# A new order for the prologue of a fused attention and expert block, with part of a convolution moved to TensorE

## The chip, the core and the metric

The kernel runs on one core of one Trainium2 chip. A core has five engines that run side by side and meet only at semaphores: TensorE (PE, with its weight loads shown as PEld), VectorE (DVE), ScalarE (ACT), GpSimd (POOL) and SyncE (SP), which here issues nearly all transfers (DMAs). The metric is the device time of one launch in microseconds. The kernel before took 808.38 us, the median of three runs (807.28 to 809.4).

## The reference

One image of 32 x 32 positions with 384 channels goes through two blocks, all in float32:

```python
# attention, on x normalised over its channels
qkv = x @ w_qkv.T + b_qkv                          # 12 heads of 32 channels
q, k, v = (layer_norm(dwconv3x3(a, w_pool)) * g + b for a in qkv)
attn = q @ k.T / sqrt(32) + rel_h + rel_w          # 1024 x 1024 per head
o = softmax(attn) @ v + q
x = x + o @ w_proj.T + b_proj
# nine experts, each token in its best expert and in expert 0
t = x + mix(expert_0(ln(x)), expert_best(ln(x)))   # 384 -> 1536 -> 384, exact gelu
```

`dwconv3x3` is a convolution of each channel by itself with nine taps; `rel_h` and `rel_w` add to each score a product of the query with a table row that depends on the distance of the two positions in height and in width.

## The kernel before, in words

Heads are done in three groups of four (4 x 32 channels fill 128 partitions), positions in eight tiles of 128. Each group has a *front*, which makes its q, k and v, and 32 *steps*, each of which makes scores of one head for two tiles of keys against half of the queries.

**The front of a group.** PE projects the tokens (`project_heads`, L841) into one of three PSUM banks that all small products share (`AUX`, handed out in the fixed order of the list `JOBS`). ACT writes the result into a padded image (`images`, L1207) and makes the first of nine taps (L1221); DVE adds the other eight (`convolve`, L1471). PE takes the mean over each head's channels away (`centered`, L850), ACT copies the result and its squares (L1187, L1188), DVE sums the squares and makes the inverse root (`statistics`, `inverse_root`), POOL multiplies the gain in (`gains`, L691), DVE multiplies by the root and adds the shift (`normalise`, L1514, L1517). For v the root is POOL's (`v_root`, L697) and DVE makes one product (L1511).

Scores are made of 16-bit pieces: a high half and what is left of it (`low`, L376). The relative terms come as products of q with the tables (L878, L880), are copied out by ACT (L1269), stored to DRAM, and loaded again *skewed* (L523, eight transfers), so that each query has its own row; ACT makes their high halves (L1191), DVE what is left. Rows of q and k are then turned by transposing transfers (L482, L491).

**Row maxima.** Softmax needs the maximum of each row of scores. PE makes a first, rough product (L898) and DVE reduces it (L1452), 64 of them per group: 32 for the first half of the queries *early*, before the group's steps, 32 for the second half *late*, in its first 16 steps.

**A step** is, on PE: four score products (L917), parts of the next group's front, row maxima, eight value or sum products (L934, L946). ACT makes the exponentials (L1332). `front_jobs` and `max_jobs` say by step number (`QKV_AT`, `CENTER_AT`, `QT_AT`, ...) which part of the next front and which maxima stand in a step; PE, ACT and DVE each run the same plan in order, so a part that isn't ready holds everything behind it on that engine.

**Before the first step** stands the *prologue*: load and normalise the tokens, turn them (L832), the tables and the one-hot columns that carry the relative terms into the scores (POOL L670 to L678, ACT L1245, L1246), and the whole front of group 0 with its 32 early maxima.

After the attention, POOL adds the output bias to the reloaded tokens (`bias`, L713), the output is projected, and the experts run.

## Time and profile before

| | |
|---|---|
| median of 3 runs | 808.38 us |
| profiled execution | 809.01 us, span 807.4 us |
| PE busy | 698.4 us (87%) |
| DVE busy | 552.5 us (68%) |
| ACT busy | 360.8 us (45%) |
| POOL busy | 91.3 us (11%) |
| granted TensorE clock, mean | 0.933 |

Busy times are sums over the whole span; a window of the span shows which engine is full there. In a timeline each row is one instruction or a run of equal ones (x is their number): start, time, engine, line, operation, what it writes and reads. A bracket behind a row is the idle time of that engine just before it, with what ended it. The clock is a share of full speed: 1.0 is 2.4 GHz and 0.5 is 1.2 GHz.

### The profile page before, as it was taken

The page shows a single profiled execution, that of the slowest core. Times are in us where ns is not written, and L with a number is a line of the kernel's source. Part 1 is how long each engine was busy: PE and PEld are TensorE (multiplying, and loading weights), DVE is VectorE, ACT ScalarE, POOL GpSimd, SP SyncE. Part 2 cuts the span into 40 slices and gives each one's busy share as a digit, 9 for nine tenths or more (in the row PEclk, how much of TensorE's full clock was granted, in tenths as well). Part 3 has the DMA queues.
Part 4 walks back from the last instruction along what each step waited for, and adds up shares of the span by engine and source line. Part 5 has one row for each costly group of instructions (what it writes and reads, how often), then busy time and mean ns, then how long its engine had stood idle before and what let it go on. Part 6 is the DMA issues. An engine that isn't in the chain of part 4 may idle for free. (4 is left out here: it accounts for less than half of the span.)

```text
span 807.4 us, 11384 instructions
## 1 busy us (share of the span) xinstructions
PE 698.4 (87%) x4144; PEld 393.5 (49%) x4144; DVE 552.5 (68%) x796; ACT 360.8 (45%) x647; POOL 91.3 (11%) x106
## 2 busy tenths in 40 slices
PE   4653388797999798879989898999999999999985
PEld 3252223442433342313223455645788888878862
DVE  4595889889879989987755176446166657566564
...
GB/s 122 16 30 122 167 20 13 47 99 141 7 53 27 27 119 171 55 34 243 60 154 1 1 88 1 62 370 136 16 333 347 364 354 372 364 346 373 301 127 166
DMA packets 109682, 118.06 MB, mean 146 GB/s; under 512 B 59389, under 2 KB 101897, under 8 KB 109513
## 3 DMA queue, kind: packets, MB, share of 16 engines
...
q14 instruction: 17, 0.14, 0.1%
...
## 5 line engine op out<-in xcount | busy, mean ns | idle before, releaser
L1332 ACT ACTIVATE prob_T<-S 128x512 f32<-128x512 f32 x192 | 104.8, 596 | 132.3 <-PE S L917 132.1
L1452 DVE TENSOR_REDUCE row_max<-AUX 128x1 f32<-128x512 f32 x192 | 124.9, 685 | 32.9 <-PE AUX L898 31.2
L898 PE MATMUL AUX<-stack_k,stack_q 128*128 128x512 f16 x192 | 75.2, 412 | 48.4 <-DVE row_max L1452 28.6
L917 PE MATMUL S<-stack_q,stack_k 128*128 128x512 f16 x384 | 103.2, 393 | 0.0
L1471 DVE SCALAR_TENSOR_TENSOR conv<-image,taps,conv 128x1024 f32<-128x1024 f32 x72 | 92.3, 1283 | 14.1 <-ACT conv L1221 12.5
L1577 DVE SCALAR_TENSOR_TENSOR w_lo<-stage,w_hi 128x1536 f16<-128x1536 f32 x48 | 81.9, 1754 | 19.2 <-ACT w_hi L1304 19.2
L1656 DVE TENSOR_SCALAR hh<-gelu 128x512 f16<-128x512 f32 x69 | 29.4, 425 | 84.0 <-ACT gelu L1388 72.7
L898 PEld LDWEIGHTS AUX<-stack_k,stack_q 128*128 128x128 f16 x192 | 19.0, 99 | 134.3 <-issue 60.7
L1024 PE MATMUL DEN<-w_hi,hh 128*128 128x384 f16 x204 | 66.5, 326 | 5.5 <-DVE w_lo L1577 2.4
L1304 ACT ACTIVATE w_hi<-stage 128x1536 f16<-128x1536 f32 x48 | 68.5, 1504 | 3.4 <-DMA stage<-in_L_ffn_W 3.3
L1024 PE MATMUL DEN<-w_lo,hh 128*128 128x384 f16 x204 | 66.5, 326 | 0.0
L1024 PE MATMUL DEN<-w_hi,hl 128*128 128x384 f16 x204 | 66.5, 326 | 0.0
L1103 PE MATMUL S<-sx_T,w 128*128 128x128 f32 x576 | 65.7, 275 | 0.2 <-ACT sx_T L1379 0.2
L1103 PEld LDWEIGHTS S<-sx_T,w 128*128 128x128 f32 x576 | 65.3, 192 | 0.8 <-ACT sx_T L1379 0.4
L917 PEld LDWEIGHTS S<-stack_q,stack_k 128*128 128x128 f16 x384 | 37.0, 100 | 51.5 <-issue 14.0
L934 PE MATMUL OT<-prob_T,v_sb 128*32 128x512 f32 x384 | 55.3, 652 | 0.0
L946 PE MATMUL DEN<-prob_T,ones 128*32 128x512 f32 x384 | 51.9, 616 | 0.0
L1657 DVE SCALAR_TENSOR_TENSOR hl<-gelu,hh 128x512 f16<-128x512 f32 x69 | 47.8, 692 | 2.4
L841 PE MATMUL AUX<-x_or_xn,w_T 128*128 128x512 f32 x108 | 48.9, 594 | 0.5 <-DVE row_max L1452 0.3
L1388 ACT ACTIVATE gelu<-S,b_s 128x128 f32<-128x128 f32 x96 | 27.3, 370 | 44.3 <-PE S L1103 40.8
L1103 PE MATMUL AUX<-sx_T,w 128*128 128x128 f32 x336 | 38.7, 275 | 0.0
L1103 PEld LDWEIGHTS AUX<-sx_T,w 128*128 128x128 f32 x336 | 38.1, 192 | 0.0
...
## 6 DMA issues: line engine op xcount, KB each, us to landing
...
```

The source lines that it names most:

```text
L841: mm = nc.tensor.matmul(bank[:, :], w_T[:, ty, k, :], xn_T[:, k, h * HALF:(h + 1) * HALF], start=(k == 0), stop=(k == KD - 1))
L898: nc.tensor.matmul(bank[:, :], stack_q1[p][:, r, t * P:(t + 1) * P], stack_k1[p][:, r, h * HALF:(h + 1) * HALF], start=True, stop=True).th ...
L917: mm = nc.tensor.matmul(S[:, u % SB, :], k[:, r, t * P:(t + 1) * P], q[:, r, h * HALF:(h + 1) * HALF], start=(k is not stack_k2), stop=(k ...
L934: mm = nc.tensor.matmul(OT[r * HD:(r + 1) * HD, :], v_sb[g % 2][:, t, r, :], prob_T[:, (GH * M + r) % PROBS, j, :], start=(t == 0), stop=( ...
L946: mm = nc.tensor.matmul(DEN[r * HD:(r + 1) * HD, :], ones32[:, :], prob_T[:, (GH * M + r) % PROBS, j, :], start=(t == 0), stop=(t == NT - ...
L1024: mm = nc.tensor.matmul(out, l, r, start=(first and n == 0), stop=(last and n == len(pairs) - 1))
L1103: mm = nc.tensor.matmul(slot_banks[b][f // FB][:, f % FB * P:(f % FB + 1) * P], w1[buf][:, k, f * P:(f + 1) * P], sx_T[:, b, k, :], start= ...
L1304: nc.scalar.activation(w2_hi[buf][:, j, :], stage[:, j, :], ACT.Copy, scale=W_SCALE).then_inc(w2_hi_split, 1)
L1332: nc.scalar.activation(prob_T[:, N % PROBS, j, :], S[:, u % SB, :], ACT.Exp).then_inc(probs_ready, 1)
L1452: nc.vector.tensor_reduce(row_max[:, r, t, h:h + 1], AUX[b][:, :], AX.X, ALU.max).then_inc(aux_done[b], 1)
L1471: ins = nc.vector.scalar_tensor_tensor(cv, shifted, taps[:, ty, k:k + 1], cv, ALU.mult, ALU.add)
L1577: nc.vector.scalar_tensor_tensor(to, src, W_SCALE, high, ALU.mult, ALU.subtract).then_inc(signal, 1)
```

## The change

The plan's step numbers move, group 1's front stands three steps later, and the front of group 0 is written out by hand for each engine. In order of the program:

- Tokens are normalised and turned in two halves; the first weight, the tap tables and the first half of the query image come between them, and DVE makes the query taps for rows 0 to 14 and 15 to 31 of the image apart. The weights are loaded ahead of the relative tables.
- POOL makes the one-hot columns first, then the centring matrix, then the tokens' inverse roots; the gains go in two halves.
- Of group 0's v taps ACT makes one, DVE two, and PE six as products of the shifted image with diagonal matrices (`v_taps`, `tap_diag`), added by DVE in two halves. Group 1 and 2 keep their nine.
- Of the eight skewed loads of group 0 four are issued by ACT. DVE makes one of the two high halves (a cast).
- Ahead of the first step stand the early maxima of heads 0 and 1 alone (16); those of heads 2 and 3 stand in steps 0 and 1, and SP turns the rows of the heads in that order. v's last product and the second half of group 1's query projection move into the steps as well.
- Late maxima of group 0 stand in steps 3 to 16, early ones of group 1 in steps 22 to 31. v's centring and its root move two steps back, the turning of q one step.
- The output bias is eight instructions in steps 3 to 10 of group 2, instead of one at its start.

```diff
-QKV_AT, CENTER_AT = (0, 2, 14), (5, 12, 22)
-EARLY_AT = (23, 25)
-QT_AT, REL_AT, REL_HI_AT, K_HI_AT = 8, (8, 9), (13, 14), 16
+QKV_AT, CENTER_AT = (0, 2, 16), (5, 12, 24)
+EARLY_AT = (23, 27)
+QT_AT, REL_AT, REL_HI_AT, K_HI_AT = 9, (9, 10), (14, 15), 16
 LATE_TO, EARLY_FROM = 16, 20
 PROJ_AT, TOKENS_AT = 21, 31
-CONV_CUT, V_AT = 4, 17
+CONV_CUT, V_CUT, V_AT = 4, 3, 17
 ROOT_STEPS = 3
-GAIN_AT, ROOT_AT = (5, 12), (24, 26)
+FIRST_ROWS = H // 2 - 1
+HEADS_FIRST = 2
+SHIFT = 3
+GAIN_AT, ROOT_AT = (5, 12), (26, 27)
 WEIGHTS_AT = (13, 14, 16, 22, 25, 26)
 OUT_LAST_AT = 3
+BIAS_AT = 3
...
-    first, last = (0, LATE_TO) if late else (EARLY_FROM, STEPS)
+    if late:
+        first, last = (SHIFT, LATE_TO + 1) if g == 0 else (0, LATE_TO)
+    else:
+        first, last = early_from(g), STEPS
...
+def first_maxima(r):
+
+    return [("max", r, th, 0) for th in range(NT)]
+
+
 def max_half(g, n, i):
 
     jobs = max_jobs(n, g, 1) + max_jobs(n, g + 1, 0)
+    if g == 0 and n < GH - HEADS_FIRST:
+        jobs = first_maxima(HEADS_FIRST + n)
     cut = (len(jobs) + 1) // 2
     return jobs[:cut] if i == 0 else jobs[cut:]
...
+        def load_relative(eng, i):
+
+            rows = skewed((NEAR + W - 1) * GH, 0, -GH) if i else skewed((RPT - 1) * GH, -GH, 0)
+            for a in range(RPT):
+                eng.dma_start(rel[a * W:(a + 1) * W, :, i * P:(i + 1) * P], rows[a]).then_inc(rel_landed, 16)
...
-                for i, rows in enumerate((skewed((RPT - 1) * GH, -GH, 0), skewed((NEAR + W - 1) * GH, 0, -GH))):
-                    for a in range(RPT):
-                        sp.dma_start(rel[a * W:(a + 1) * W, :, i * P:(i + 1) * P], rows[a]).then_inc(rel_landed, 16)
+                for i in range(2 if g > 1 else 1):
+                    load_relative(sp, i)
 
...
                     sp.wait_ge(scores_full, 2 * STEPS * (f - 1))
+                if f == 0:
+                    sp.wait_ge(k_hi_written, g)
+                    sp.wait_ge(one_hot_rows, 1)
+                    turn("k1", stack_k1[p], 0)
                 sp.wait_ge(q_lo_written, g)
+                if f == 1:
+                    turn_q2(0, 1, GH - 1)
                 sp.wait_ge(rel_hi_written, 2 * g)
-                for r in range(GH):
+                for r in range(GH if f else 1):
                     turn("q1", stack_q1[p], r)
+                if f == 0:
+                    turn("k1", stack_k1[p], 1)
+                    turn("q1", stack_q1[p], 1)
                 if f:
-                    turn_q2(f - 1, 1, GH - 1)
-                sp.wait_ge(k_hi_written, g)
-                sp.wait_ge(one_hot_rows, 1)
...
@@ -554,8 +605,10 @@
                 if f == 0:
                     for r in range(GH):
                         turn_k2(f, r)
-                    for r in range(GH):
                         turn_q2(f, 0, r)
+                        if r + 2 < GH:
+                            turn("k1", stack_k1[p], r + 2)
+                            turn("q1", stack_q1[p], r + 2)
...
             def gains(g, ty):
 
-                yv = cent[ty][:, :, :, :]
                 for h in range(2):
+                    yv = cent[ty][:, h * HT:(h + 1) * HT, :, :]
                     b, n = at(("center", ty, h, g))
                     pool.wait_ge(aux_done[b], n + 1)
-                pool.tensor_tensor(yv, yv, gain[:, ty, :, :].unsqueeze(1).to_broadcast([P, NT, GH, HD]), ALU.mult).then_inc(gain_done, 1)
+                    pool.tensor_tensor(yv, yv, gain[:, ty, :, :].unsqueeze(1).to_broadcast([P, HT, GH, HD]),
+                                       ALU.mult).then_inc(gain_done, 1)
 
             def v_root(g, h):
...
+            def bias(t):
+
+                if t == 0:
+                    pool.wait_ge(x_reloaded, 16)
+                pool.wait_ge(probs_ready, 2 * (STEPS * (NG - 1) + BIAS_AT + t))
+                pool.tensor_tensor(x[:, t, :], x[:, t, :], bp_row[:, :], ALU.add).then_inc(bias_added, 1)
```

The prologue of PE, ACT and DVE:

```diff
-                front(0, n)
-                for i in range(2):
-                    maxima(-1, n, i)
+            pe.wait_ge(consts, 1)
+            turn_input(0)
+            turn_weights(0, (0,))
+            pe.wait_ge(rel_loaded, N_REL)
+            pe.wait_ge(consts, 3)
+            tables(0)
+            project_heads(0, 0, 0)
+            turn_input(1)
+            project_heads(0, 1, 0)
+            turn_weights(0, (1,))
+            for h in range(2):
+                project_heads(1, h, 0)
+            pe.wait_ge(consts, 4)
+            for h in range(2):
+                centered(0, h, 0)
+            tables(1)
+            turn_weights(0, (2,))
+            pe.wait_ge(b1_loaded, 16)
+            bank, full = begin(("b1", 0, 0, 0))
+            nc.tensor.transpose(bank[:, 0:E * NF], b1_raw[:, :], ident[0:E * NF, 0:E * NF]).then_inc(full, 1)
+            for h in range(2):
+                project_heads(2, h, 0)
+            turn_queries(0)
+            for h in range(2):
+                relative(0, h)
+            for h in range(2):
+                centered(1, h, 0)
+            pe.wait_ge(first_taps, 3)
+            pe.wait_ge(diagonals, 1)
+            for h in range(2):
+                bank, full = begin(("v_taps", 0, h, 0))
+                for k in range(V_CUT, TAPS):
+                    y = k // 3 + h * H // 2
+                    mm = nc.tensor.matmul(bank[:, :].rearrange("p (y w) -> p y w", w=W), tap_diag[:, k - V_CUT, :],
+                                          image[0][:, y:y + H // 2, k % 3:k % 3 + W], start=(k == V_CUT), stop=(k == TAPS - 1))
+                mm.then_inc(full, 1)
+            row_maxima(first_maxima(0))
+            for h in range(2):
+                centered(2, h, 0)
+            turn_weights(1)
+            row_maxima(first_maxima(1)[:HT])
+            project_heads(0, 0, 1)
+            row_maxima(first_maxima(1)[HT:])
+
...
                     nc.scalar.activation(xh[h][:, k, :], AUX[b][:, :], ACT.Copy).then_inc(x2_hi, 1)
 
-            for n in range(STEPS):
-                front(0, n)
+            turned_input(0)
+            turned_weights(0, (0,))
+            act.wait_ge(table_zero, 1)
+            tables(0)
+            act.wait_ge(one_hots, 1)
+            one_hots_to(ts_k[0])
+            images(0, 0, 0)
+            turned_input(1)
+            one_hots_to(ts_k[1]).then_inc(one_hot_rows, 1)
+            images(0, 1, 0)
+            turned_weights(0, (1,))
+            for h in range(2):
+                images(1, h, 0)
+            for h in range(2):
+                centered(0, h, 0)
+            tables(1)
+            turned_weights(0, (2,))
+            bank, done = begin(("b1", 0, 0, 0))
+            nc.scalar.activation(b1_T[:, :], bank[:, 0:E * NF], ACT.Copy).then_inc(done, 1)
+            act.wait_ge(x_normed, NT)
+            for k in range(V_CUT, TAPS):
+                last = nc.scalar.activation(tap_diag[:, k - V_CUT, :], ident[:, :], ACT.Copy, scale=taps[:, 2, k:k + 1])
+            last.then_inc(diagonals, 1)
+            for h in range(2):
+                images(2, h, 0)
+            turned_queries(0)
+            relative(0, range(HT))
+            hi(ts_q1[:, :, :, 3 * HD:P], cent[0][:, :, :, :]).then_inc(q_hi_written, 1)
+            relative(0, range(HT, NT))
+            for h in range(2):
+                centered(1, h, 0)
+            hi(ts_q2[0][:, :, :, 0:HD], cent[0][:, :, :, :])
+            act.wait_ge(rel_stored, 16 * NT // 2)
+            load_relative(act, 1)
+            keys_hi(0)
+            act.wait_ge(rel_landed, 16 * 2 * RPT)
+            rel_hi(0, 0)
+            act.wait_ge(q_lo_written, 1)
+            for h in range(2):
+                centered(2, h, 0)
+            turned_weights(1)
+            images(0, 0, 1)
             for g in range(NG):
                 for n in range(STEPS):
...
+                convolve(2, g, 1, TAPS, shift_ + V_AT, shift_ + CENTER_AT[2])
 
                 for n in range(EARLY_FROM, STEPS):
                     maxima(g - 1, n + 1)
-                    if n == CENTER_AT[2] + 2:
+                    if n == shift_ + CENTER_AT[2] + 2:
                         statistics(2, g)
                         if g >= 2:
 
                             dve.wait_ge(pv_done, 2 * KP * (g - 1))
-                    if n == ROOT_AT[1] + 1:
+                    if n == shift_ + ROOT_AT[1] + 1:
                         normalise(2, g)
 
                     if g and OUT_AT <= n < OUT_AT + 4:
                         epilogue(2 * (g - 1), n - OUT_AT)
 
-            for g in range(NG):
+            convolve(0, 0, rows=(0, FIRST_ROWS))
+            convolve(0, 0, rows=(FIRST_ROWS, H))
+            convolve(1, 0, 1, CONV_CUT)
+            statistics(0, 0)
+            normalise(0, 0)
+            convolve(1, 0, CONV_CUT)
+            dve.wait_ge(q_hi_written, 1)
+            low(dve, ts_q1[:, :, :, 0:HD], cent[0][:, :, :, :], ts_q1[:, :, :, 3 * HD:P]).then_inc(q_lo_written, 1)
+            convolve(2, 0, 1, V_CUT)
+            statistics(1, 0)
+            normalise(1, 0)
+            dve.wait_ge(rel_landed, 16 * 2 * RPT)
+            nc.vector.tensor_copy(ts_q1[:, :, :, 2 * HD:3 * HD].rearrange("p r t c -> p t r c"),
+                                  rel[:, :, P:2 * P].rearrange("p t (j r) -> p t r j", r=GH)).then_inc(rel_hi_written, 1)
+            dve.wait_ge(k_hi_written, 1)
+            low(dve, ts_k[1][:, :, :, 0:HD], cent[1][:, :, :, :], ts_k[0][:, :, :, 0:HD]).then_inc(lo_written, 1)
+            for h in range(2):
+                b, n = at(("v_taps", 0, h, 0))
+                dve.wait_ge(aux_full[b], n + 1)
+                half = conv[0][:, h * HALF:(h + 1) * HALF]
+                nc.vector.tensor_tensor(half, AUX[b][:, :], half, ALU.add).then_inc(aux_done[b], 1)
+                dve.wait_ge(aux_done[b], n + 1)
+            dve.sem_inc(conv_done, 1)
+            dve.wait_ge(rel_hi_written, 2)
+            for c in range(2):
+                rel_low(dve, c, 0)
+            row_maxima(first_maxima(0))
+            row_maxima(first_maxima(1)[:HT])
+            statistics(2, 0)
+            row_maxima(first_maxima(1)[HT:])
+
```

What this does to the order of the instructions, at three places. POOL, from the clearing of the relative table (`table`) on, before:

```order
L651 MEMSET table 128x504
L654 TENSOR_TENSOR rstd<-var_eps,neg_half 128x8
L657 MEMSET center 128x128
L658 AFFINE_SELECT center<-center 128x128
L660 AFFINE_SELECT center<-center 128x128
L662 TENSOR_TENSOR center<-center,ident 128x128
L663 MEMSET ones 128x32
L664 CAST ident<-ident 128x128
L667 TENSOR_SCALAR gain<-gain 128x128
L668 TENSOR_SCALAR shift<-shift 128x128
L670 MEMSET eh 128x256
```

and now (four more rows, the first of the one-hot columns `eh` and `ew` and their clearing stand ahead of the first of these):

```order
L709 AFFINE_SELECT eh<-eh 128x256
L694 AFFINE_SELECT ew<-ew 128x32 x3
L713 AFFINE_SELECT ew<-ew 128x32
L717 MEMSET center 128x128
L718 AFFINE_SELECT center<-center 128x128
L720 AFFINE_SELECT center<-center 128x128
L722 TENSOR_TENSOR center<-center,ident 128x128
L723 MEMSET ones 128x32
L724 CAST ident<-ident 128x128
L730 TENSOR_TENSOR rstd<-var_eps,neg_half 128x4 x2
L733 TENSOR_SCALAR gain<-gain 128x128
```

The inverse roots of the tokens (`rstd`) stood right behind the table; now all one-hot selects and the centring matrix (`center`) stand ahead of them, and they are two of half the size.

PE, from the centring of v to the third set of score products (`S`), before (`AUX<-stack_k,stack_q` are row maxima, `AUX<-ident,rel_or_w` the next weights):

```order
L850 MATMUL AUX<-center,conv 128x128 x4
L810 MATMUL AUX<-ident,rel_or_w 128x128 x9
L898 MATMUL AUX<-stack_k,stack_q 128x512 x5
L841 MATMUL AUX<-x_or_xn,w_T 128x512 x3
L898 MATMUL AUX<-stack_k,stack_q 128x512 x3
L841 MATMUL AUX<-x_or_xn,w_T 128x512 x3
L898 MATMUL AUX<-stack_k,stack_q 128x512 x16
L917 MATMUL S<-stack_q,stack_k 128x512 x4
L898 MATMUL AUX<-stack_k,stack_q 128x512 x2
L917 MATMUL S<-stack_q,stack_k 128x512 x4
L898 MATMUL AUX<-stack_k,stack_q 128x512 x2
L917 MATMUL S<-stack_q,stack_k 128x512 x4
```

and now, from the v products (`AUX<-image,x_first`):

```order
L1076 MATMUL AUX<-image,x_first 128x512 x12
L964 MATMUL AUX<-stack_k,stack_q 128x512 x8
L905 MATMUL AUX<-center,conv 128x128 x8
L868 MATMUL AUX<-ident,rel_or_w 128x128 x9
L964 MATMUL AUX<-stack_k,stack_q 128x512 x4
L896 MATMUL AUX<-x_or_xn,w_T 128x512 x3
L964 MATMUL AUX<-stack_k,stack_q 128x512 x4
L983 MATMUL S<-stack_q,stack_k 128x512 x4
L896 MATMUL AUX<-x_or_xn,w_T 128x512 x3
L964 MATMUL AUX<-stack_k,stack_q 128x512 x8
L983 MATMUL S<-stack_q,stack_k 128x512 x4
L964 MATMUL AUX<-stack_k,stack_q 128x512 x8
```

Of the 32 maxima ahead of the first score 16 stay, and they no longer stand around the projections; eight each stand behind the first and the second set of scores, the third and the fourth set follow at once behind these rows, and the twelve v products stand ahead of the first maximum.

DVE, from the shift of k into the row maxima, before (`ts_q<-rel_or_w` is what is left of the relative rows):

```order
L1517 TENSOR_TENSOR cent<-cent,shift 128x1024
L376 TENSOR_TENSOR ts_q<-rel_or_w,ts_q 128x8x4x32 x2
L376 TENSOR_TENSOR ts_k<-cent,ts_k 128x8x4x32
L1471 SCALAR_TENSOR_TENSOR conv<-image,taps,conv 128x1024 x7
L1452 TENSOR_REDUCE row_max<-AUX 128x1 x2
L1471 SCALAR_TENSOR_TENSOR conv<-image,taps,conv 128x1024
L1452 TENSOR_REDUCE row_max<-AUX 128x1 x6
```

and now:

```order
L1699 TENSOR_TENSOR cent<-cent,shift 128x1024
L1771 CAST ts_q<-rel_or_w 128x8x4x32
L421 TENSOR_TENSOR ts_k<-cent,ts_k 128x8x4x32
L1779 TENSOR_TENSOR conv<-AUX,conv 128x512 x2
L421 TENSOR_TENSOR ts_q<-rel_or_w,ts_q 128x8x4x32 x2
L1632 TENSOR_REDUCE row_max<-AUX 128x1 x8
L1639 TENSOR_REDUCE row_max<-row_max 128x4
L1640 TENSOR_SCALAR ts_q<-row_max 128x4
L1632 TENSOR_REDUCE row_max<-AUX 128x1 x4
```

Eight taps of v went from here: two stand earlier, six are PE's, and two additions came (`conv<-AUX,conv`).

## Rows read from the trace of the kernel before

**Rows 1.** Windows cut at each group's first score (busy us, instructions, clock, DMA)
```profile
0.00:120.46 120.46, 63.05 (x221) 37.06 (x222) 83.85 (x126) 43.36 (x79) 27.65 (x36) 0.79 0.35 80
120.46:240.47 120.01, 107.49 (x550) 42.97 (x549) 102.79 (x149) 63.37 (x106) 10.87 (x4) 0.94 0.29 60
240.47:365.26 124.79, 107.84 (x561) 40.31 (x560) 113.67 (x152) 60.89 (x102) 17.50 (x5) 0.90 0.33 74
365.26:807.40 442.14, 420.04 (x2815) 273.16 (x2813) 252.16 (x370) 193.16 (x360) 35.24 (x61) 0.98 0.58 208
```

**Rows 2.** Timeline of PE in group 0 (start, us; in brackets idle before, releaser)
```profile
120.46 1.91 PE L917 MATMUL S<-stack_q,stack_k 128*128 128x512 f16 x4
130.14 1.03 PE L917 MATMUL S<-stack_q,stack_k 128*128 128x512 f16 x4
152.04 1.97 PE L868 MATMUL AUX<-ident,cent 128*128 128x128 f32 x8 [3.98 <-DVE cent L1517]
202.04 0.61 PE L898 MATMUL AUX<-stack_k,stack_q 128*128 128x512 f16 x1 [4.80 <-DVE row_max L1452]
```

**Rows 3.** Timeline of DVE, prologue and start of group 0
```profile
7.91 1.02 DVE L1424 BATCH_NORM_STATS2 bn<-x_first 128x6 f32<-128x384 f32 x2 [1.44 <-DMA x_first<-in_x]
13.52 3.21 DVE L1439 TENSOR_SCALAR normed_or_o<-x_first,mean_var,rstd 128x384 f32<-128x384 f32 x8
29.19 14.46 DVE L1471 SCALAR_TENSOR_TENSOR conv<-image,taps,conv 128x1024 f32<-128x1024 f32 x11 [12.46 <-ACT conv L1221]
50.86 1.22 DVE L1517 TENSOR_TENSOR cent<-cent,shift 128x1024 f32<-128x1024 f32 x1
70.27 1.22 DVE L1517 TENSOR_TENSOR cent<-cent,shift 128x1024 f32<-128x1024 f32 x1
74.98 1.98 DVE L376 TENSOR_TENSOR ts_q<-rel_or_w,ts_q 128x1024 f16<-128x1024 f32 x1 [3.49 <-ACT ts_q L1191]
91.58 1.29 DVE L1452 TENSOR_REDUCE row_max<-AUX 128x1 f32<-128x512 f32 x2
116.93 4.87 DVE L1452 TENSOR_REDUCE row_max<-AUX 128x1 f32<-128x512 f32 x8
122.11 2.60 DVE L1471 SCALAR_TENSOR_TENSOR conv<-image,taps,conv 128x1024 f32<-128x1024 f32 x2
```

**Rows 4.** Timeline of ACT (ScalarE), prologue
```profile
12.76 1.28 ACT L1168 ACT_TABLE_LOAD   x1 [12.76 <-PE AUX L822]
19.98 2.06 ACT L1176 ACTIVATE x_or_xn<-AUX 128x512 f32<-128x512 f32 x4 [0.26 <-PE AUX L832]
61.24 0.50 ACT L1269 ACTIVATE rel_or_w<-AUX 128x392 f32<-128x392 f32 x1 [0.17 <-PE AUX L880]
64.05 0.44 ACT L1245 ACTIVATE ts_k<-eh 128x256 f16<-128x256 f32 x1
68.64 0.42 ACT L1246 ACTIVATE ts_k<-ew 128x256 f16<-128x256 f32 x1
72.95 2.00 ACT L1191 ACTIVATE ts_q<-rel_or_w 128x1024 f16<-128x1024 f32 x1 [3.90 <-DMA rel_or_w<-rel_rows]
```

**Rows 5.** Timeline of POOL, start of the prologue
```profile
1.42 0.28 POOL L641 TENSOR_SCALAR_AFFINE_SELECT ident<-ident 128x128 f32<-128x128 f32 x1 [0.25 <-POOL ident L644]
33.61 3.63 POOL L641 TENSOR_SCALAR_AFFINE_SELECT ew<-ew 128x32 f32<-128x32 f32 x3
```

**Rows 6.** Timeline of SP's queue, the skewed loads of group 0
```profile
65.92 3.79 SPq L523 DMA_DIRECT2D rel_or_w<-rel_rows  x8
```

**Rows 7.** Timelines of POOL, DVE and PE at the bias, end of group 1
```profile
341.51 6.14 POOL L697 TENSOR_TENSOR head_rstd<-head_var,neg_half 128x16 f32<-128x16 f32 x2 [40.38 <-DVE head_var L1488]
347.61 6.68 POOL L713 TENSOR_TENSOR x_or_xn<-x_or_xn,bp_row 128x3072 f32<-128x3072 f32 x1
347.72 7.65 DVE L1511 TENSOR_TENSOR v_sb<-cent,head_rstd 128x1024 f32<-128x1024 f32 x1
356.12 0.59 PE L898 MATMUL AUX<-stack_k,stack_q 128*128 128x512 f16 x1 [5.57 <-DVE row_max L1452]
```

343 lines of the change are left out of this document (195 added, 148 removed).

## The prediction

> **What bounds the kernel now.** I read the windows cut at the first score of each group first. The prologue (0 to 120.46) has DVE busy for 84 us and PE for 63: neither is full. Group 0 (120.01 long) and group 1 (124.79) have PE busy 107.5 and 107.8, DVE 102.8 and 113.7: two nearly full engines that wait for each other. Group 2 and the experts, 442 us, are not touched but for the bias [rows 1]. Then the timeline of one engine at a time, with the idle time in front of each row. In the prologue the work hops: DVE stands 12.46 us before its first tap at 29.19 for ScalarE's image; ScalarE stands 3.90 for the skewed rows; DVE makes 32 row maxima, from 91.58 to 122, around which nothing else is left to do [rows 3, 4]. In the groups PE stands 3.98 for the query transpose and 4.80 for a maximum that DVE has not taken [rows 2]. In group 1 the bias lies across DVE [rows 7]. So a gain in the prologue is worth its full size only if group 0 then doesn't give it back; I follow the chain to the first score of group 1.
>
> The profiled execution took 809.0 (span 807.4 and 1.6 around it), 0.6 over the median of 808.4, which is nothing here: a measurement tells 0.3%, 2.4 us, from no change.
>
> **Step 1, the first tap.** Half of the tokens now go ahead. Statistics of the third quarter end at 7.91 + 1.02 = 8.9, four tiles are normalised at 3.21 / 8 = 0.40 each, to 10.6 [rows 3], if POOL has the root by then. POOL now builds the one-hots first, six selects. Beside DVE's convolutions three of them took 3.63, 1.21 each; a select four times as long, with DVE idle, took 0.28 [rows 5]. So the six cost 1.7 to 7.3. At the lower price POOL is there about when the first variances are; at the upper 5.6 later. I take the lower, as DVE only gathers statistics then.
>
> The Trainium skill ("SBUF — State Buffer", Who interferes with whom) has an explanation for both rows: DVE and GpSimd share a port pair as an exclusive lock, taken by DVE for two SBUF inputs, as a tap has, not for one. By it POOL is on time, and the sum stays as below; how the upper price would show is rival 1.
>
> ScalarE: table load 1.28 from 10.9, three token tiles at 2.06 / 4 = 0.52, to 13.8; one weight and the tap tables 2.1; eight one-hots at 0.31 (16 from 64.05 to 69.06), 2.5; half an image and half a first tap 1.4 [rows 4] (the small ones by size from the 0.52 for 512 columns). First tap on DVE at 19.8 instead of 29.2.
>
> **Step 2, queries.** Eight taps of 480 and eight of 544 columns: 10.5 if in proportion to the 1.31 of a whole tap (14.46 / 11), 12.1 if each has 0.2 of its own. I take 12.1: done at 32.0, against 29.19 + 8 x 1.31 = 39.7 [rows 3]. From there to the shifted queries it was 12.4 (52.08); the gain on POOL in halves takes 1 off: 43.4, 8.7 early.
>
> **Step 3, keys.** From queries to shifted keys it was 19.4 (71.49) [rows 3]. The relative tiles now go ahead of two copies on ScalarE, and two v taps (2.6) fill a wait that DVE had; 1.5 less: 61.3.
>
> **Step 4, skewed rows.** They were there 11.2 us after the last relative tile (61.74 to 72.95) [rows 4], of which eight issues on SP were 3.79 [rows 6]. Four on each of two queues save 1.9 at most; 0 if the transfers are what takes the time. The last tile is now out near 52.5 (ScalarE makes four tiles before the copy of the queries and four after), so 61.8 to 63.7, about with the keys; I take the first. ScalarE waits for the stores before it issues its four; behind that wait stand the copies of the keys, due at 61.3, while the stores land near 57: nothing is held up.
>
> **Step 5, first maximum.** DVE then has the cast of one half (2.0, by the 1.98 of a subtraction with the same skewed input), a key remainder 1.2 (a tap's price, less the waits), two additions of the v products 0.7 each (half a tap), two skewed remainders 2.0 each: 8.6, and 0.9 for the semaphores between them, an estimate: 70.8 instead of 91.58 [rows 3]. Six v taps, 7.9 us, have left DVE. The twelve products cost PE 5 to 10 us between 55 and 66, where PE now stands idle; without that cover they would be at most 4 late.
>
> **Step 6, first scores.** Ahead of them stood 32 maxima; now 16, heads 0 and 1 only: 16 x 0.61 (4.87 for eight) and 0.4 for the small ends of each head, v's squares 1.5 (two sums of a maximum's size and a small one), an estimated 2.4 for the next weights, which are loaded only after the remainders and turned on PE between heads 0 and 1, less the 1.5 that PE runs ahead: 13.1, so 84 instead of 120.46 [rows 2, 3]. That is 36 us, but not all is won.
>
> **Step 7, steps 0 to 2.** Heads 2 and 3 are now made inside steps 0 and 1: 2 x 5.3 and v's product 1.2 on DVE, then a transposing transfer before the score of head 3 may start, some 3 us as the last skewed load from its issue (69.71) to its use (72.95): step 3 near 102.3 instead of 130.14 [rows 2, 4, 6], 27.8 early. DVE takes up group 1 near 98 instead of 122.11 [rows 3], 24 early.
>
> **Step 8, the rest of group 0.** From step 3 to group 1 it was 110.3 (130.14 to 240.47). Added: one key projection (2.7) and six maxima (1.8), which stood ahead of step 3. Taken: of the 3.98 about 2, as the transpose comes one step later but the maxima of that step still find all three banks taken; of the 4.80 nearly all, as the early maxima start after four of v's taps instead of seven (3 x 1.31 = 3.9) [rows 2, 3]. 108.5: group 1 starts at 210.8, 29.7 early. If DVE kept every idle microsecond it has now, only its own 24 would remain.
>
> **Step 9, group 1.** POOL's bias, 6.68 in one instruction, starts at 347.61; DVE's v product starts at 347.72 and lasts 7.65, to 1.1 after the bias; PE waits 5.57 [rows 7], and products after a wait run at the lower clock for a while (four score products took 1.91 at 120.46 after the waits of the prologue, 1.03 at 130.14 [rows 2]); two such sets are 1.8. About 7.4 go, since the bias is cut in eight and put into group 2, behind waits for the exponentials; behind POOL's waits stand only the routing constants, which the transfers of zero rows take up much later. By the skill's rule named above the lock is held for the whole instruction, and the two ends, 354.29 and 355.37, agree. Against it: v's statistics now stand two steps ahead of v's product instead of three, and POOL's two roots take 6.14 [rows 7] of two steps that are some 5 (107.8 of PE over 32, and less at their end): 1.2 lost. Two taps fewer ahead of the early maxima: 2.6, of which I take half, as DVE is nearly full. Net 7.5 (4 to 12). The eight pieces of 0.84 in group 2 meet a DVE that makes one maximum a half step: 0 to 1, I take 0.
>
> **Sum:** 809.0 - 29.7 - 7.5 = 771.8; **772**.
>
> **Rivals.**
> 1. *POOL late.* If the selects keep their 1.21, the root comes 5.6 later, and every later step of the prologue hangs on it: 777. For it: the row of three. Against it: the row of one, with DVE idle.
> 2. *Group 0 gives it back.* DVE has 16 maxima and a v product more in group 0's stage, 9.8 and 1.2 on top of 102.8. If DVE's start (24 early) and not PE's is what counts, and in group 1 DVE is the bound so that only the bias is won (5): 809 - 24 - 5 = 780; with the late transfer of step 4 (1.9) and v's products uncovered (4), 786. For it: DVE's 113.7 of 124.8 in group 1. Against it: the longest waits in both groups are PE's for a DVE that is late by its order, not by its sum.
> 3. *PE at the lower clock: slower.* The first four score products took 1.91 at the lower of the two levels (1.2 GHz), at 130.14 they took 1.03 (2.4 GHz) [rows 2]; score and value products of a step together would cost 1.75 more, 56 us over 32 steps. If the new pattern of short waits in the steps of group 0 kept the clock down through more than 21 steps, the 37 us are gone; through all 32 it is 772 + 56 = 828. Against it: 0.94 granted in group 0 with the waits it has [rows 1]. It would need a wait in nearly every step.
> 4. *The prologue does better:* half taps in proportion, transfer hidden, group 1 at its best: 760.
>
> **How the numbers follow.** Forecast 0.62 (765 to 779 by its own bounds), POOL late 0.14, group 0 gives back 0.13, better than 765 0.07, lower clock 0.04. The range 762 to 786 leaves out the clock case and the ends of the others, under 2 in 10. Faster by over 0.3%: all but the clock case and a corner of the second: 0.94; within 0.3%: 0.02; slower: 0.04.
>
> **What would show it.** The first tap near 20 (25 says rival 1, with the selects at 1.2 each on POOL); shifted queries near 43, keys near 61; first maximum near 71; the first score near 84, and PE standing some 3 us before the fourth step; group 1's first score near 211; no v product of 7 us. Wrong it would be if the first score comes after 95, if the stage from it to group 1 grows by more than 10 over 120, or if the granted clock of group 0 falls under 0.8.

## The result and the profile after

The changed kernel took 786.56 us (median of four runs, 784.33 to 790.78), beside 808.89 for the kernel before in the same comparison: a ratio of 0.973, with an interval of 0.968 to 0.978. It is faster, by 22 us; 36.4 were forecast, and the time lies just outside the range of 762 to 786. The profiled execution took 784.9, with a span of 783.3. These are its windows, cut at the first score, at the scores of the fourth step, and at the first scores of group 1 and of group 2. The columns are those of [rows 1]: the stretch, its length, busy time of PE, PEld, DVE, ACT and POOL, then the granted clock and the DMA share.

```profile
0.00:87.45 87.45, 62.46 (x223) 35.13 (x224) 68.28 (x111) 41.39 (x83) 19.42 (x38) 0.92 0.40 95
87.45:105.45 18.00, 12.11 (x36) 3.93 (x35) 15.71 (x28) 5.19 (x8) 4.23 (x2) 0.91 0.42 80
105.45:222.20 116.75, 105.00 (x537) 41.56 (x538) 93.89 (x140) 60.07 (x100) 10.85 (x6) 0.96 0.29 61
222.20:341.90 119.70, 104.05 (x562) 39.46 (x561) 106.06 (x154) 60.86 (x103) 10.84 (x6) 0.97 0.32 76
341.90:783.30 441.40, 419.89 (x2815) 273.19 (x2813) 252.86 (x370) 193.21 (x360) 43.22 (x69) 0.98 0.58 209
```

| stage | before | forecast | after | missed by |
|---|---|---|---|---|
| prologue, to the first score | 120.5 | 84 | 87.45 | +3.45 |
| first to fourth step | 9.7 | 18.3 | 18.0 | -0.3 |
| fourth step to group 1 | 110.3 | 108.5 | 116.75 | +8.25 |
| group 1 | 124.8 | 117.3 | 119.7 | +2.4 |
| group 2 and the experts | 442.1 | 442.1 | 441.4 | -0.7 |

The last column sums to 13.1, as does 784.9 less 771.8. So two thirds of the miss lie in one stage, to which the plan added only one projection and six maxima. First the prologue, in the timeline of VectorE (start, us, what it does; in brackets the idle time before and what ended it); these rows answer to [rows 3].

```profile
20.14 6.00 DVE L1653 SCALAR_TENSOR_TENSOR conv<-image,taps,conv 128x480 f32<-128x480 f32 x8 [5.16 <-ACT conv L1323]
...
34.14 5.79 DVE L1653 SCALAR_TENSOR_TENSOR conv<-image,taps,conv 128x1024 f32<-128x1024 f32 x3 [1.21 <-ACT conv L1332]
...
44.99 1.22 DVE L1699 TENSOR_TENSOR cent<-cent,shift 128x1024 f32<-128x1024 f32 x1
...
63.42 1.23 DVE L1699 TENSOR_TENSOR cent<-cent,shift 128x1024 f32<-128x1024 f32 x1
65.65 1.11 DVE L1771 CAST ts_q<-rel_or_w 128x1024 f16<-128x1024 f32 x1 [1.00 <-DMA rel_or_w<-rel_rows]
...
73.14 4.86 DVE L1632 TENSOR_REDUCE row_max<-AUX 128x1 f32<-128x512 f32 x8
...
81.92 2.48 DVE L1632 TENSOR_REDUCE row_max<-AUX 128x1 f32<-128x512 f32 x4 [3.52 <-PE AUX L964]
```

The first tap starts at 20.14 (19.8 forecast). The shifted queries end at 46.2 (43.4), the keys at 64.7 (61.3), the skewed rows are there at 65.65 (61.8), the first maximum starts at 73.14 (70.8). GpSimd's timeline shows that the selects kept to the lower price, three in 0.93; the third row is the gain of the queries, beside which VectorE's three key taps at 34.14 took 5.79:

```profile
4.31 0.93 POOL L694 TENSOR_SCALAR_AFFINE_SELECT ew<-ew 128x32 f32<-128x32 f32 x3
...
7.29 1.05 POOL L730 TENSOR_TENSOR rstd<-var_eps,neg_half 128x4 f32<-128x4 f32 x1
...
35.36 3.48 POOL L746 TENSOR_TENSOR cent<-cent,gain 128x512 f32<-128x512 f32 x2 [1.19 <-ACT sq L1293]
```

Then the timeline of TensorE from the fourth step to group 1, every wait of over 1 us; it answers to [rows 2].

```profile
105.45 1.55 PE L983 MATMUL S<-stack_q,stack_k 128*128 128x512 f16 x4 [2.65 <-issue]
...
138.76 0.39 PE L964 MATMUL AUX<-stack_k,stack_q 128*128 128x512 f16 x1 [3.06 <-DVE row_max L1632]
...
167.31 1.04 PE L983 MATMUL S<-stack_q,stack_k 128*128 128x512 f16 x4 [1.85 <-DMA stack_q<-ts_q]
...
183.55 0.39 PE L964 MATMUL AUX<-stack_k,stack_q 128*128 128x512 f16 x1 [1.55 <-DVE row_max L1632]
...
204.72 1.99 PE L905 MATMUL AUX<-center,conv 128*128 128x128 f32 x8 [3.37 <-DVE row_max L1632]
```

VectorE's timeline just before the last of them:

```profile
198.41 3.54 DVE L1712 RECIPROCAL den<-den 128x256 f32<-128x256 f32 x2
201.98 0.69 DVE L1714 TENSOR_TENSOR o_raw<-o_raw,den 128x512 f32<-128x512 f32 x1
202.71 0.55 DVE L1715 TENSOR_SCALAR o_raw<-o_raw,gain_v,shift_v 128x512 f32<-128x512 f32 x1
203.28 0.69 DVE L1717 TENSOR_TENSOR normed_or_o<-o_raw,q_T 128x512 f32<-128x512 f32 x1
203.89 1.88 DVE L1632 TENSOR_REDUCE row_max<-AUX 128x1 f32<-128x512 f32 x3
```

The two waits that were there before, 3.98 for the queries and 4.80 for a maximum, are down to 3.06 and 1.55, but two new ones stand beside them: 1.85 for turned rows at the twentieth step, and 3.37 ahead of v's centring. In that last one VectorE does the whole output of the first half of the queries, two reciprocals and three products, 5.5 us in one piece, and no bank comes free. In the kernel before, the same five instructions stood among row maxima (VectorE's timeline of that kernel):

```profile
205.70 1.74 DVE L1530 RECIPROCAL den<-den 128x256 f32<-128x256 f32 x1
208.43 1.29 DVE L1452 TENSOR_REDUCE row_max<-AUX 128x1 f32<-128x512 f32 x2 [0.99 <-PE AUX L898]
...
210.89 1.75 DVE L1530 RECIPROCAL den<-den 128x256 f32<-128x256 f32 x1
...
215.66 0.68 DVE L1532 TENSOR_TENSOR o_raw<-o_raw,den 128x512 f32<-128x512 f32 x1
```

The reason is in the plan. VectorE takes the maxima of each step between v's taps, up to the step of v's centring; that step moved from 22 to 27 (three for the shift, two for the centring), while the output stayed in steps 21 to 24. So the maxima of those steps are behind it already, and none is left to stand between its pieces. In group 1 the centring moved by two steps, and four of the five stand together.

### The profile page after: what moved, and what is told of

Its sections match the earlier page's. It is cut to its first block and busy times, and to the rows that moved or that the text cites. A ratio compares the mean times of both kernels' runs of the same rounds, so it can differ in the third digit from the quotient of the medians.

```text
span 783.3 us, 11458 instructions
## 1 busy us (share of the span) xinstructions
PE 703.5 (90%) x4168; PEld 393.3 (50%) x4168; DVE 536.8 (69%) x802; ACT 360.7 (46%) x653; POOL 88.6 (11%) x120
## 5 line engine op out<-in xcount | busy, mean ns | idle before, releaser
L1632 DVE TENSOR_REDUCE row_max<-AUX 128x1 f32<-128x512 f32 x192 | 123.3, 684 | 34.2 <-PE AUX L964 33.2
L983 PE MATMUL S<-stack_q,stack_k 128*128 128x512 f16 x384 | 101.1, 387 | 4.5 <-issue 2.6
L964 PE MATMUL AUX<-stack_k,stack_q 128*128 128x512 f16 x192 | 73.4, 406 | 27.0 <-DVE row_max L1632 21.1
L1653 DVE SCALAR_TENSOR_TENSOR conv<-image,taps,conv 128x1024 f32<-128x1024 f32 (+2 forms) x74 | 88.1, 1191 | 12.9 <-ACT conv L1332 6.0
L983 PEld LDWEIGHTS S<-stack_q,stack_k 128*128 128x128 f16 x384 | 36.4, 99 | 56.2 <-issue 15.2
L896 PE MATMUL AUX<-x_or_xn,w_T 128*128 128x512 f32 x108 | 51.0, 612 | 5.0 <-ACT w_T L1270 2.9
L1000 PE MATMUL OT<-prob_T,v_sb 128*32 128x512 f32 x384 | 53.1, 629 | 0.0
L1548 ACT ACTIVATE gelu<-S,b_s 128x128 f32<-128x128 f32 x96 | 27.3, 371 | 44.3 <-PE S L1211 40.8
## 6 DMA issues: line engine op xcount, KB each, us to landing
w<-in_L_ffn_W SPq DMA_DIRECT2D x48, 768.0 KB, 6.3
stage<-in_L_ffn_W SPq DMA_DIRECT2D x48, 768.0 KB, 7.2
```

Source lines behind the costliest of these rows:

```text
L896: mm = nc.tensor.matmul(bank[:, :], w_T[:, ty, k, :], xn_T[:, k, h * HALF:(h + 1) * HALF], start=(k == 0), stop=(k == KD - 1))
L964: nc.tensor.matmul(bank[:, :], stack_q1[p][:, r, t * P:(t + 1) * P], stack_k1[p][:, r, h * HALF:(h + 1) * HALF], start=True, stop=True).th ...
L983: mm = nc.tensor.matmul(S[:, u % SB, :], k[:, r, t * P:(t + 1) * P], q[:, r, h * HALF:(h + 1) * HALF], start=(k is not stack_k2), stop=(k ...
L1000: mm = nc.tensor.matmul(OT[r * HD:(r + 1) * HD, :], v_sb[g % 2][:, t, r, :], prob_T[:, (GH * M + r) % PROBS, j, :], start=(t == 0), stop=( ...
L1632: nc.vector.tensor_reduce(row_max[:, r, t, h:h + 1], AUX[b][:, :], AX.X, ALU.max).then_inc(aux_done[b], 1)
L1653: ins = nc.vector.scalar_tensor_tensor(to, shifted, taps[:, ty, k:k + 1], to, ALU.mult, ALU.add)
```

## The experiments

Each is the changed kernel with one edit, unless said otherwise. The stages are read from one profiled execution each. In executions of kernels whose edit leaves a stage alone, the stage from the fourth step to group 1 took 116.1 to 118.1 us and group 1 took 119.6 to 121.8, so less than about 2 us in a stage is not read as an effect. The first tap started between 19.5 and 22.9 (more on this at the end), so the prologue is compared from the first tap on; where no edit touches it, it took 43.4 to 44.5 from there to the keys and 66.7 to 68.2 to the first score.

| kernel | us | first tap | tap to keys | tap to first score | fourth step to group 1 | group 1 |
|---|---|---|---|---|---|---|
| changed kernel | 786.6 | 20.1 | 44.5 | 67.3 | 116.8 | 119.6 |
| epi_spread | 777.7 | 21.8 | 43.4 | 66.8 | 111.4 | 119.1 |
| bias_one | 795.9 | 22.3 | 44.0 | 67.8 | 117.0 | 129.1 |
| v_dve | 792.3 | 20.0 | 44.5 | 73.7 | 116.1 | 120.7 |
| cut2 | 787.3 | 22.1 | 42.8 | 66.6 | 117.0 | 120.7 |
| w2cut2 | 788.9 | 21.9 | 42.7 | 66.4 | 117.1 | 120.4 |
| center2 | 785.4 | 22.9 | 44.0 | 65.4 | 116.2 | 120.6 |
| sp_loads | 788.7 | 22.8 | 44.0 | 67.8 | 117.0 | 120.7 |
| max_mid | 789.7 | 20.0 | 44.3 | 68.0 | 115.9 | 122.1 |
| shift2 | 782.8 | 20.1 | 44.5 | 67.4 | 116.2 | 119.5 |
| late16 | 787.9 | 22.0 | 43.4 | 66.7 | 118.1 | 121.8 |
| vroot_late | 784.4 | 19.5 | 44.5 | 68.2 | 118.1 | 119.3 |
| combo3 | 775.6 | 21.4 | 42.7 | 63.9 | 111.6 | 117.5 |

Beside the changed kernel, the five for which a ratio is given below were timed in several runs; the others have one time each, and only their stages are used.

### The output in one piece: epi_spread

```diff
-                    if g and OUT_AT <= n < OUT_AT + 4:
-                        epilogue(2 * (g - 1), n - OUT_AT)
+                    at_ = n - OUT_AT - 2 - shift_
+                    if 0 <= at_ < 4:
+                        epilogue(2 * (g - 1), at_)
```

> The changed kernel, with the five output instructions of a group's first half on VectorE (two reciprocals, three products) set between the early maxima of four steps, instead of one behind the other. Theory A (the changed plan moved v's taps three steps later but left these five where they were, so that they stand in one piece of 5.4 us in which no PSUM bank comes free): the wait of 3.37 us before v's centring in group 0 and that of 2.98 in group 1 go nearly whole, group 0 from its fourth step on falls from 116.75 to about 113 and group 1 from 119.7 to about 117, the whole to about 779 to 781. Rival B (VectorE's sum of work sets both stages, and any wait removed comes back at the next place): both stages within 1 us of where they were, the whole 784 to 786.

777.7 us, a ratio to the kernel before of 0.961 (0.958 to 0.965), against 0.973 for the changed kernel: theory A in group 0. VectorE now takes three maxima between the pieces, and TensorE's 3.37 is gone; VectorE's timeline of this kernel:

```profile
198.81 1.75 DVE L1712 RECIPROCAL den<-den 128x256 f32<-128x256 f32 x1
200.60 1.89 DVE L1632 TENSOR_REDUCE row_max<-AUX 128x1 f32<-128x512 f32 x3
202.40 1.74 DVE L1712 RECIPROCAL den<-den 128x256 f32<-128x256 f32 x1
204.18 1.89 DVE L1632 TENSOR_REDUCE row_max<-AUX 128x1 f32<-128x512 f32 x3
205.98 0.68 DVE L1714 TENSOR_TENSOR o_raw<-o_raw,den 128x512 f32<-128x512 f32 x1
```

The stage fell by 5.4 (4.7 to 6.7 against the untouched executions), more than the wait. (The medians differ by 8.9, the two profiled executions by 4.7; the stages do not show where the rest lies.) What came behind the wait also ran slower: v's centring took 1.99 where it takes 1.05 in epi_spread, and in the changed kernel the granted clock of that stretch is 0.52, which is the lower level of 1.2 GHz, right behind a stretch in which TensorE did next to nothing. In the next 2.40 us, to 209.00, it is 0.67. At the full clock the work of these two stretches would have been some 1.7 shorter, an estimate from the two shares; with the wait that is 5.1 of the 5.4. Two windows of the changed kernel, and the same centring in TensorE's timeline of epi_spread:

```profile
201.20:204.72 3.52, 0.15 (x1) 0.03 (x1) 3.42 (x6) 0.91 (x2) 0.00 (x0) 1.00 0.00 0
204.72:206.60 1.88, 1.88 (x9) 1.82 (x10) 1.05 (x2) 0.00 (x0) 0.00 (x0) 0.52 0.00 0
```

```profile
201.59 1.05 PE L905 MATMUL AUX<-center,conv 128*128 128x128 f32 x8
```

In group 1 the 2.98 goes too, but 1.3 of it comes back in waits of 0.64 and 0.62 a little later, and the stage is 119.1 instead of 119.6, where theory A gave about 117: no gain there can be told from the scatter. Rival B, that VectorE's sum sets the stage, is refuted there: its work is the same 93.9 and 93.5 us in both kernels.

### The other waits of group 0: max_mid, shift2, late16

```diff
# max_mid
-                    maxima(g - 1, shift_of(g) + CENTER_AT[ty] + (3 if ty else 2))
+                    maxima(g - 1, shift_of(g) + CENTER_AT[ty] + 3)
# shift2
-SHIFT = 3
+SHIFT = 2
# late16
-        first, last = (SHIFT, LATE_TO + 1) if g == 0 else (0, LATE_TO)
+        first, last = (SHIFT, LATE_TO) if g == 0 else (0, LATE_TO)
```

> The changed kernel, with the waiting late maxima of group 0 taken by VectorE between the two products that finish the next group's queries, instead of behind both. Theory A (what was left of the wait for the next queries, 3.06 us before a maximum, is this maximum's place behind VectorE's root and two products, a chain of 6.1 us): the maxima come 1.2 us earlier, the wait of 3.06 falls to about 1.8, but the queries end 1.2 to 2.5 later, so the query transposition waits instead; group 0 from its fourth step on within 0.7 us of 116.75. Rival B (the wait was the maximum's alone): that stage 1.2 us shorter or more.

> The changed kernel with the front of group 1 two steps later instead of three (and group 0's late maxima from step 2). Theory A (the shift moves VectorE's work of group 0 past its end: v's last product of group 1 stands in group 1's first step, and the next front starts late, which costs group 1 the three new waits of 1.47, 1.63 and 1.15): group 1 shorter by 1 to 3 us from 119.7, while group 0 from its fourth step on is longer by about as much, since the queries are due a step earlier: sum of both within 1.5 us of 236.4. Rival B (VectorE has the room and three steps were too many): group 0 not longer, the sum 2 us shorter or more. Rival C (three steps are needed): group 0 longer by over 3 us.

> The changed kernel with group 0's late maxima in steps 3 to 15, the last of them one step earlier. Theory A (the 1.85 us that TensorE waits at the twentieth step for turned rows of the queries are the price of starting the late maxima three steps later: the last of them ends at 164.8, and the transfer that turns its rows lands at 167.3): the wait falls to 0.5 or less, group 0 from its fourth step on 1 to 2 us shorter than the 117.0 that it takes in the kernels with this part unchanged. Rival B (VectorE is full there, the maxima come no earlier): the wait stays, or as much is waited for maxima in the steps before.

Three edits of the order, and three times the wait moved. With max_mid the maximum waits 1.91 instead of 3.06, then the query transposition waits 0.47 (TensorE's timeline):

```profile
137.77 0.39 PE L964 MATMUL AUX<-stack_k,stack_q 128*128 128x512 f16 x1 [1.91 <-DVE row_max L1632]
...
139.50 1.97 PE L915 MATMUL AUX<-ident,cent 128*128 128x128 f32 x8 [0.47 <-DVE cent L1699]
```

The stage, 115.9, is at the edge of what it takes untouched: theory A. With shift2 the wait for the turned rows falls from 1.85 to 0.19 and 3.26 stands where 3.06 stood; the two stages make 235.6 against 236.4, so a shift of two steps does as well as one of three. Its theory A was right on the sum, not on the mechanism: only the first of group 1's three new waits shrank (1.47 to 0.56). With late16 the wait at the twentieth step is 0.27, of another kind, but the one before the queries is 4.04 (TensorE's timeline):

```profile
140.15 0.61 PE L964 MATMUL AUX<-stack_k,stack_q 128*128 128x512 f16 x1 [4.04 <-DVE row_max L1632]
...
170.57 0.60 PE L983 MATMUL S<-stack_q,stack_k 128*128 128x512 f16 x2 [0.27 <-ACT prob_T L1490]
```

118.1 for the stage: no gain, rival B. So none of these three places is the one badly placed instruction: up to the twentieth step VectorE has eight taps, the query statistics and the late maxima to do before the second half of the queries, and each order tried waits somewhere. Which part of that chain (VectorE, or ScalarE's squares that it waits for twice) has the last word was not tried.

### The bias and v's root in group 1: bias_one, vroot_late

```diff
# bias_one: one instruction again, at the first step of group 2
...
-                pool.wait_ge(probs_ready, 2 * (STEPS * (NG - 1) + BIAS_AT + t))
-                pool.tensor_tensor(x[:, t, :], x[:, t, :], bp_row[:, :], ALU.add).then_inc(bias_added, 1)
+                pool.tensor_tensor(x[:, :, :], x[:, :, :], bp_row[:, :].unsqueeze(1).to_broadcast([P, NT, D]),
+                                   ALU.add).then_inc(bias_added, 1)
...
# vroot_late
-                    if n == shift_ + ROOT_AT[1] + 1:
+                    if n == (31 if g == 1 else ROOT_AT[1] + 2):
```

> The changed kernel with the output bias as one GpSimd instruction at the start of group 2's plan, as in the kernel before. Theory A (it lies across VectorE's v product at the end of group 1, as before): the bias near 336 for 6.7 us, the v product 7 to 8 us instead of 1.23 and TensorE waiting 4 to 6 us more, group 1 from 119.7 to about 124.5, the whole about 789 to 791. Rival B (with the new spacing the v product is behind the bias only in part, since GpSimd's root now ends later and the bias with it): group 1 longer by under 2 us.

> The changed kernel with v's last product for group 2 one step later on VectorE, so that GpSimd's two roots (5.8 us) have three steps again. Theory A (the 1.65 us that VectorE waits for the root, and the 1.19 that TensorE then waits for a maximum, come from the root's two steps alone): both waits go, group 1 about 1.2 us shorter, to 118.5. Rival B (VectorE is late there anyway): within 0.5 us.

With one bias the kernel takes 795.9 (0.984, 0.979 to 0.989), and group 1 is 9.5 longer (7.3 to 9.5 against the untouched executions), where theory A gave 4.8: the mechanism is A's, the size is not. GpSimd, VectorE and TensorE in its timelines:

```profile
333.91 5.76 POOL L753 TENSOR_TENSOR head_rstd<-head_var,neg_half 128x16 f32<-128x16 f32 x2 [49.26 <-DVE head_var L1669]
339.64 6.66 POOL L770 TENSOR_TENSOR x_or_xn<-x_or_xn,bp_row 128x3072 f32<-128x3072 f32 x1
```

```profile
339.71 7.67 DVE L1692 TENSOR_TENSOR v_sb<-cent,head_rstd 128x1024 f32<-128x1024 f32 x1 [1.64 <-POOL head_rstd L753]
```

```profile
348.04 0.61 PE L963 MATMUL AUX<-stack_k,stack_q 128*128 128x512 f16 x1 [7.63 <-DVE row_max L1631]
```

Bias and v product start together, and TensorE waits 7.63 instead of 1.19; its granted clock then reads 0.50 from 348 to 352 us. The product ends 1.1 after the bias, as in [rows 7]. The Trainium skill ("SBUF — State Buffer", Who interferes with whom) has VectorE and GpSimd share a port pair under a lock that is held for a whole instruction; the 7.67 beside the bias and the 1.23 without it agree. In the changed kernel the eight pieces took 1.00 each (0.84 forecast) among group 2's maxima, and that stage did not grow.

Without the split bias, group 1 would thus be 4.3 longer than before. In the changed kernel VectorE stands 1.65 for v's root, and TensorE 1.19 for the maximum behind it. With vroot_late both waits are gone (the product follows a maximum at once), and group 1 takes 119.3, at the short end of the untouched ones: theory A's mechanism; its 1.2 is too small to be told by the stage. VectorE's timeline of the changed kernel, then of vroot_late:

```profile
335.82 1.23 DVE L1693 TENSOR_TENSOR v_sb<-cent,head_rstd 128x1024 f32<-128x1024 f32 x1 [1.65 <-POOL head_rstd L753]
```

```profile
338.62 1.21 DVE L1693 TENSOR_TENSOR v_sb<-cent,head_rstd 128x1024 f32<-128x1024 f32 x1
```

### The prologue: v_dve, sp_loads, cut2, w2cut2, center2

```diff
# v_dve: the twelve products go from TensorE, and on VectorE
...
-                nc.vector.tensor_tensor(half, AUX[b][:, :], half, ALU.add).then_inc(aux_done[b], 1)
...
+            convolve(2, 0, V_CUT)
# sp_loads
-            load_relative(act, 1)
...
-                for i in range(2 if g > 1 else 1):
+                for i in range(2):
```

> The changed kernel with the six v taps of the prologue back on VectorE, in the place of the two additions, and no products of them on TensorE (ScalarE still makes the diagonals). Theory A (VectorE is the chain from the landed rows to the first maximum, TensorE's 10.5 us of products lie in its idle time): six taps at 1.31 less two additions at 0.7, so the first maximum 6.4 us later, first score near 93.9 and the whole about 791 to 793. Rival B (VectorE's later waits for TensorE, 3.5 us between the first and second head, take part of it up): first score near 90.5, the whole about 788. Rival C (the products on TensorE cost as much as they save): no change.

> The changed kernel with all eight skewed loads of group 0 on SP's queue, none on ScalarE's. Theory A (the issues set the landing, 0.46 us each): the loads land 1.9 us later after the last relative tile than the 10.0 of now, the first maximum and the first score 1.9 later. Rival B (the transfers, not the issues, take the time): landing and first score within 0.4 us. For comparison from the first tap on: 45.5 us to the landing and 67.3 to the first score in the changed kernel.

792.3 (0.980, 0.977 to 0.984); the first score stands at 93.72 with the tap at 20.00, 6.3 later than in the changed kernel: theory A. So the six taps on TensorE are worth 6 us, and their 10.5 us there cost next to nothing. Splitting the issues is worth nothing. All eight on SP take twice as long to issue and land no later: 9.5 us from the last relative tile (ready at 57.8) to the landing, which VectorE's cast shows, beside 10.0 with two queues (55.67 to 65.65). Rival B on the result; that the transfers themselves set the landing is not shown apart. SP's queue and VectorE in the timelines of sp_loads:

```profile
60.41 3.81 SPq L417 DMA_DIRECT2D rel_or_w<-rel_rows  x8
```

```profile
67.27 1.12 DVE L1770 CAST ts_q<-rel_or_w 128x1024 f16<-128x1024 f32 x1 [0.47 <-DMA rel_or_w<-rel_rows]
```

```diff
# cut2 (and w2cut2)
-CONV_CUT, V_CUT, V_AT = 4, 3, 17
+CONV_CUT, V_CUT, V_AT = 2, 3, 17
# w2cut2, on PE; the copies on ACT and the list of jobs follow
-            turn_weights(0, (1,))
+            turn_weights(0, (1, 2))
...
-            turn_weights(0, (2,))
# center2, on PE; the list of jobs follows
-            row_maxima(first_maxima(0))
             for h in range(2):
                 centered(2, h, 0)
+            row_maxima(first_maxima(0))
```

> The changed kernel with one key tap instead of three on VectorE ahead of the query statistics of the prologue. Theory A (the three taps, 5.79 us beside GpSimd's gain products instead of 3.9, are what made the shifted queries 2.8 us later than forecast, and the relative products, the stores and the keys all hang on them): shifted queries ready near 43 instead of 46.2, the first score near 84.5 instead of 87.45, the whole about 3 us less, 781 to 783. Rival B (the two taps then stand in front of the keys, which decide the first maximum): queries early, keys still near 64.6, first score within 0.7 us, the whole unchanged.

> The changed kernel with one key tap instead of three ahead of the query statistics, and v's weights turned right behind the keys' weights, so that v's projection doesn't hold TensorE when the queries are ready. Theory A (with one key tap alone the queries were 3.5 us earlier but TensorE was in v's projection until 47.05 and ScalarE in v's image until 49.08, which gave 2 of it back): the last relative tile, 35.5 us after the first tap in the changed kernel and 33.9 with one key tap, comes at 32 to 32.5; keys 1 to 1.5 and first score about 1.5 to 2 earlier than the changed kernel's 67.3 after the tap. Rival B (VectorE's key and v taps hold the keys): keys and first score within 0.7 of those with one key tap alone (42.8 and 66.6).

> The changed kernel with v's centring on TensorE ahead of the first head's row maxima in the prologue, instead of behind them. Theory A (the 3.52 us for which VectorE stands between the maxima of the first and the second head are TensorE's and ScalarE's work on v's centring and the next weights, and TensorE stands idle 4.8 us just before the first maximum): the wait falls to 1 to 1.5 us, the first score comes 2 to 2.5 us earlier after the first tap, 65 instead of 67.3, the whole 782 to 783. Rival B (the next weights alone set that wait): first score within 0.5 us.

With one key tap ahead of them the shifted queries end 9.75 after the last query tap (35.05 to 44.80) instead of 13.3 (32.93 to 46.21): theory A's cause of the late queries is right, and it changes nothing, as rival B had it: 787.3 (0.974, 0.970 to 0.977). With v's weights early as well, the last relative tile comes 30.6 after the first tap (33.8 to 35.5 in the executions that leave it alone), and the first score 66.4 after it, 0.2 less than with cut2 and 0.3 below the shortest untouched one: rival B again. The rows then wait for VectorE: the cast starts right behind the shift of the keys, with no idle time in front of it, and what waits next is the remainder of the keys, for ScalarE (VectorE's timeline).

```profile
64.49 1.11 DVE L1769 CAST ts_q<-rel_or_w 128x1024 f16<-128x1024 f32 x1
66.64 1.22 DVE L421 TENSOR_TENSOR ts_k<-cent,ts_k 128x1024 f16<-128x1024 f32 x1 [1.04 <-ACT ts_k L1295]
```

So the keys hold the first maximum, and the keys hang on VectorE's own taps; from the tap to the keys it is 42.8 and 42.7 with these edits. center2 is worth 1.9 at the first score (1.3 to 2.8 against the untouched executions): TensorE centres v where it stood idle, and VectorE waits 1.92 instead of 3.52 between the first and the second head (its timeline): theory A, whose 1 to 1.5 for that wait was too low.

```profile
82.78 2.48 DVE L1632 TENSOR_REDUCE row_max<-AUX 128x1 f32<-128x512 f32 x4 [1.92 <-PE AUX L964]
```

### Four edits together: combo3

epi_spread, vroot_late, center2 and w2cut2 in one kernel.

> The changed kernel with four of these edits together: the output instructions spread, v's last product for group 2 a step later, v's centring ahead of the first maxima, and one key tap ahead of the query statistics with v's weights turned early. If the gains add up: 5.6 in group 0, 1.5 in group 1, and 3.5 to 4.5 in the prologue, 777.7 less 4.5 to 5.5: 772 to 773. If the prologue's is eaten up behind the first score: 776 to 777.

775.6 (0.957, 0.954 to 0.961; six runs from 768.0 to 777.9). From the tap to the first score it takes 63.9 instead of 67.3, and the two groups take 111.6 and 117.5: group 0 keeps what epi_spread gave, and group 1 is 2.1 shorter, where the single edits gave 0.5 and 0.3. From the first tap to group 2 it takes 311.0, 10.7 less than the changed kernel, and its time is 11.0 less. The time lies between the two forecasts, some 3 above the one in which the gains add up; the stages themselves do add up, as the single edits gave some 9 in them. Against epi_spread alone the time is not told apart: the intervals overlap. Both beat the changed kernel clearly, and epi_spread needs three lines for it.

## Why the prediction was right or wrong

*Steps 1, 5, 6 and 7* hold within 2 us each. Token roots: the lower price, so rival 1 is out. That the first tap met its 19.8 within 0.3 is in part luck: in eight of the thirteen profiled executions it started at 21.4 to 22.9. From the landed rows to the first maximum 7.5 were needed, not the 9.5 that the terms of step 5 make (its 70.8 counts them from the keys, not from the later rows): the cast took 1.11, not 2.0. From there to the first score 14.3, not 13.1: the wait of 3.52 for v's centring and the weights was put at 2.4. These two misses partly cancel. The fourth step's wait was forecast at some 3 and is 2.65. But the terms of step 7 (10.6, 1.2 and some 3) make 14.8, not its 18.3; the measured 18.0 holds besides them 1.9 of the second head's maxima, still to be made at the first score, and a wait of VectorE of 2.00 for TensorE. That stage was met by a number that its terms don't give.

*Step 2* failed by 1.9 in its second half: from the query taps to the shifted queries 13.3, not 11.4. The three key taps ahead of the statistics were in its 12.4 already, as the row of eleven taps in [rows 3] has them. From the last of them to the shifted queries it now takes 6.3 instead of 8.4, more than the 1 that the step took off. But the early gain lies beside the taps, which took 5.79 instead of 3.9, and ahead of them VectorE waits 1.21 for ScalarE's first key tap; the step had neither. cut2 shows that two of the taps cost 3.5, and, with w2cut2, that next to nothing hangs on the queries here: the keys decide.

*Step 3* is off by 0.5. *Step 4* took 1.9 for the two queues; they gave nothing, its lower bound of 0 was right (sp_loads). *The v taps* are as forecast: 6.3 measured, 7.9 less 1.4 forecast.

*Step 8* is the one that failed: the rest of group 0 took 116.8 instead of 108.5. Its added work is right (TensorE's 105.0 busy us against 99.6 are 5.4, forecast 4.5). Its gains are not: "of the 3.98 about 2" gave 0.9, and "of the 4.80 nearly all" gave 3.2 and a new wait of 3.37, which with the slow products behind it costs 5.4 (epi_spread), and one of 1.85. The step priced the waits that it could see in the profile before, and did not read the new order of VectorE for what now stands side by side: the output kept its step numbers while v's taps, with the maxima between them, ran on to a centring five steps later. With epi_spread the stage is 111.4, still 2.9 over. The waits make more than that: 1.05 are the rest of the query wait, 1.55 that of the maximum, 1.85 the turned rows; against them TensorE's busy time is 102.1, 2.0 less than the 104.1 that the step allows.

*Step 9* got 5.2 of 7.5 net. The bias was worth 9.5, not 7.4: TensorE waits longer than before, as the product also stands behind the root. Against it stood 4.3, not about 0: v's root (1.19, forecast 1.2), the output in one piece (2.98) and the three waits early in the group (1.47, 1.63 and 1.15), less what other waits gave back (the 4.80 for a maximum is 2.03).

Of the rivals, the second came nearest to the time (780 to 786), by luck: its sum of VectorE's work as the limit is what epi_spread refutes. The third, the lower clock through the group, is out: 0.96 was granted from the fourth step on. The fourth is out too, as the prologue took 3.45 longer than forecast. Of the signs given for a wrong forecast one showed: from the first score to group 1 it took 134.8, 14.8 over the 120 of before, where the steps themselves allowed 126.8.
